# Newton chains and extra columns moved from VectorE to GpSimd, routing in two groups instead of three

## The diff under test

The Newton chains of both norms (now with a multiplication by -0.5 in place of the shift for the first guess, and with 14 operations), the score scales, the negated means and the extra columns are made by GpSimd. The first norm is done in three pieces, of tiles 0 to 3, 4 to 7 and 8 to 15. Routing has two groups of eight tiles; TensorE counts the second one after the last tile's logits. The coefficients of the softmax take three operations instead of four. Lines that are cut are signalling, renamed helpers and the old one-hot functions.

```diff
-        GROUPS = ((0, 2 * KT), (2 * KT, 3 * KT), (3 * KT, NT))
+        GROUPS = ((0, 2 * KT), (2 * KT, NT))
+        HOMES = ((0, 2 * KT), (2 * KT, 3 * KT), (3 * KT, NT))
...
+            def inverse_root(norm, a, z, to):
+
+                v, y, t = veps[:, norm, a:z], guess[:, norm, a:z], tmp[:, norm, a:z]
+                link(pool.tensor_scalar(v, mv[:, norm, a:z, 1], EPS, None, ALU.add))
+                link(pool.tensor_scalar(y.bitcast(I32), v.bitcast(I32), -0.5, float(RSQRT_MAGIC), ALU.mult, ALU.add))
+                for n in range(3):
+                    link(pool.tensor_tensor(t, y, y, ALU.mult))
+                    link(pool.tensor_tensor(t, t, v, ALU.mult))
+                    link(pool.tensor_scalar(t, t, -0.5, 1.5, ALU.mult, ALU.add))
+                    link(pool.tensor_tensor(y if n < 2 else to, y, t, ALU.mult))
+
+            def score_scales(a, z):
+                inverse_root(0, a, z, guess[:, 0, a:z])
+                link(pool.tensor_scalar(nesc[:, a:z], guess[:, 0, a:z], -scale, None, ALU.mult))
+                pool.tensor_scalar(esc[:, a:z], guess[:, 0, a:z], scale, None, ALU.mult).then_inc(s_esc, 1)
+
+
+            pool.wait_ge(s_sd, 1)
+            score_scales(0, KT)
+            pool.wait_ge(s_st, 1)
+            score_scales(KT, 2 * KT)
...
+            pool.wait_ge(s_sd, 2)
+            score_scales(2 * KT, NT)
+            pool.wait_ge(s_tg, 1)
+            for c, by in enumerate((-1.0, -root)):
+                last = pool.tensor_scalar(mean2[:, c, :], mv[:, 0, :, 0], mean_add[:, 0:1], by, ALU.add, ALU.mult)
+            last.then_inc(s_m2, 1)
             split_low(pool, 0)
...
+            pool.wait_ge(s_sq, NT)
+            inverse_root(1, 0, NT, rstd[:, :])
+            pool.tensor_tensor(extra[:, :, 2 * TOP_K + 1], mean2[:, 0, :], rstd[:, :], ALU.mult)
+            pool.tensor_copy(extra[:, :, 2 * TOP_K], rstd[:, :])
+            pool.wait_ge(s_tp, B + 1)
+            link(pool.tensor_tensor(gap[:, :], top[:, :, 0], top[:, :, 1], ALU.subtract))
+            pool.tensor_tensor(gap[:, :], gap[:, :], rstd[:, :], ALU.mult).then_inc(s_gap, 1)
+            pool.tensor_copy(extra[:, :, TOP_K:2 * TOP_K], index[:, :, 0:TOP_K]).then_inc(s_norm, 1)
...
+                if i == 0:
+                    act.wait_ge(s_m2, 1)
...
-                if i == NT - 2:
-                    count(1)
             route(NT - 1)
             place(0)
-            place(1)
             warm(bank[3], 4)
-            count(2)
+            count(1)
...
-            def guessed(norm, a, z):
-
-                v, y = veps[:, norm, a:z], guess[:, norm, a:z]
-                link(dve.tensor_scalar(v, mv[:, norm, a:z, 1], EPS, None, ALU.add))
-                link(dve.tensor_scalar(y.bitcast(I32), v.bitcast(I32), 1, None, ALU.arith_shift_right))
-                return dve.tensor_scalar(y.bitcast(I32), y.bitcast(I32), -1.0, float(RSQRT_MAGIC), ALU.mult, ALU.add)
-
-            def squared(norm, a, z):
-                return dve.tensor_tensor(tmp[:, norm, a:z], guess[:, norm, a:z], guess[:, norm, a:z], ALU.mult)
-
-            def error(norm, a, z):
-                return dve.scalar_tensor_tensor(out=tmp[:, norm, a:z], in0=tmp[:, norm, a:z], scalar=-0.5,
-                                                in1=veps[:, norm, a:z], op0=ALU.mult, op1=ALU.mult)
-
-            def better(norm, a, z, to=None):
-                return dve.scalar_tensor_tensor(out=guess[:, norm, a:z] if to is None else to, in0=tmp[:, norm, a:z],
-                                                scalar=1.5, in1=guess[:, norm, a:z], op0=ALU.add, op1=ALU.mult)
...
+                dve.wait_ge(s_esc, min(b, 2) + 1)
                 dve.tensor_tensor(ebi[:, i:i + 1], smax[:, i:i + 1], nesc[:, i:i + 1], ALU.mult).then_inc(s_eb, 1)
...
-                link(dve.tensor_scalar(lv, smax[:, a:z], ALL_MASKED, None, ALU.is_gt))
+                step(dve.tensor_scalar(lv, smax[:, a:z], ALL_MASKED, tgates[:, 0:1], ALU.is_gt, ALU.mult))
                 dve.wait_ge(s_e, z)
-                link(dve.tensor_tensor(cf, esum[:, a:z], lv, ALU.mult))
-                link(dve.reciprocal(cf, cf))
-                dve.scalar_tensor_tensor(out=cf, in0=cf, scalar=tgates[:, 0:1], in1=lv, op0=ALU.mult,
-                                         op1=ALU.mult).then_inc(s_coef, 1)
+                link(dve.reciprocal(cf, esum[:, a:z]))
+                dve.tensor_tensor(cf, cf, lv, ALU.mult).then_inc(s_coef, 1)
...
-            link(last)
-            score_scales(0, KT)
-            dve.wait_ge(s_esc, 1)
+            last.then_inc(s_sd, 1)
+            dve.wait_ge(s_sd, 1)
...
-            link(last)
+            last.then_inc(s_sd, 1)
+            dve.wait_ge(s_sd, 2)
             dve.wait_ge(s_st, 1)
-            score_scales(KT, NT)
-            dve.wait_ge(s_esc, 2)
             dve.wait_ge(s_tg, 1)
-            for c, by in enumerate((-1.0, -root)):
-                step(dve.tensor_scalar(mean2[:, c, :], mv[:, 0, :, 0], mean_add[:, 0:1], by, ALU.add, ALU.mult))
             dve.wait_ge(s_cm, 1)
...
-                onehots(0, i)
-            top2(*GROUPS[1])
+                onehots(i)
+            top2(2 * KT, 3 * KT)
+            top2(3 * KT, NT - 1)
+            top2(NT - 1, NT)
             choose(*GROUPS[1])
             low_quarter(dve, 4, 2)
             low_quarter(dve, 4, 3)
-            locate(1)
-
-            dve.wait_ge(s_sq, NT)
-            at = step(guessed(1, 0, NT))
-            for n, i in enumerate(range(*GROUPS[1])):
-                if n >= 3:
-                    onehots(1, i)
-                    continue
-                onehot_lane(1, i, 0)
-                need(at)
-                at = step(squared(1, 0, NT))
-                onehot_column(1, i, 0)
-                need(at)
-                at = step(error(1, 0, NT))
-                onehot_lane(1, i, 1)
-                need(at)
-                at = step(better(1, 0, NT, rstd[:, :] if n == 2 else None))
-                onehot_column(1, i, 1).then_inc(s_oh, 1)
-            norm_at = at
-            top2(NT - KT, NT - 1)
-            top2(NT - 1, NT)
-            choose(*GROUPS[2])
-
-
-            gap_at = step(dve.tensor_tensor(gap[:, :], top[:, :, 0], top[:, :, 1], ALU.subtract))
-            step(dve.tensor_copy(extra[:, :, TOP_K:2 * TOP_K], index[:, :, 0:TOP_K]))
-            need(norm_at)
-            dve.tensor_tensor(extra[:, :, 2 * TOP_K + 1], mean2[:, 0, :], rstd[:, :], ALU.mult)
-            dve.tensor_copy(extra[:, :, 2 * TOP_K], rstd[:, :]).then_inc(s_norm, 1)
-            need(gap_at)
-            dve.tensor_tensor(gap[:, :], gap[:, :], rstd[:, :], ALU.mult).then_inc(s_gap, 1)
-
-
-            a, z = GROUPS[2]
-            dve.wait_ge(s_rank, 3)
+
+
+            a, z = GROUPS[1]
+            dve.wait_ge(s_rank, 2)
...
-            onehots(2, a)
-            onehots(2, a + 1)
-            dve.wait_ge(s_tile, 1)
-            tile_at = step(dve.tensor_copy(column_tile[:, :], ps_tile))
-            onehots(2, a + 2)
-            need(tile_at)
-            dve.tensor_scalar(column_sel[:, :], tile_row[:, :], column_tile[:, 0:1], None, ALU.is_equal).then_inc(s_sel, 1)
-            onehots(2, a + 3)
-            dve.wait_ge(s_sl, 3)
+            for i in range(a, z):
+                if i == z - 4:
+                    dve.wait_ge(s_tile, 1)
+                    tile_at = step(dve.tensor_copy(column_tile[:, :], ps_tile))
+                if i == z - 2:
+                    need(tile_at)
+                    dve.tensor_scalar(column_sel[:, :], tile_row[:, :], column_tile[:, 0:1], None,
+                                      ALU.is_equal).then_inc(s_sel, 1)
+                onehots(i)
+            dve.wait_ge(s_sl, 2)
```

More of the change, by code:

```diff
@@ L178, in gated_attention_moe, with onehot @@
         wslot = sb("wslot", [P, TILES])
-        GROUPS = ((0, 2 * KT), (2 * KT, 3 * KT), (3 * KT, NT))
+        GROUPS = ((0, 2 * KT), (2 * KT, NT))
+        HOMES = ((0, 2 * KT), (2 * KT, 3 * KT), (3 * KT, NT))
         r_onehots = (region[:, ROW_BUFS * ROW:ROW_BUFS * ROW + 4 * S], onehots_2, r_y[:, 0:TOP_K * KT * P])
-        def onehot(g, which, i, c):
-            a, z = GROUPS[g]
-            t = r_onehots[g].bitcast(F16)
+        def onehot(which, i, c):
+            home = max(0, i // KT - 1)
+            a, z = HOMES[home]
+            t = r_onehots[home].bitcast(F16)
             at = (which * (z - a) * TOP_K + (i - a) * TOP_K + c) * P
@@ L231, in gated_attention_moe @@
         s_am = sem("second_batch_means_made")
+        s_sd = sem("statistics_made")
+        s_m2 = sem("x1_means_ready")
         s_st = sem("second_batch_statistics_made")
@@ L412, in _ @@
             last.then_inc(s_hi[0], 1)
-            pool.wait_ge(s_esc, 2)
+            pool.wait_ge(s_sd, 2)
[4 more added lines that the diff above has]
+            last.then_inc(s_m2, 1)
             split_low(pool, 0)
@@ L790, in count @@
                     pe.wait_ge(s_t2, NT)
-                if g < 2:
                     warm(bank[3], 5)
```

(15 more changed lines are left out.)

## The computation

```python
q, k = ctx @ Wq.T + bq, ctx @ Wk.T + bk           # per batch, 512 x 128
scores = (q @ k.T) * 128 ** -0.5 * layernorm(x)   # elementwise, 512 x 512
x1 = x + tanh(g_xattn) * softmax(masked(scores))
n = layernorm(x1)                                 # mean and 1 / sqrt(variance + eps)
logits = n @ w_gate                               # 8 experts
top_logits, top_idx = top_k(logits, 2)
weights = softmax(top_logits)
# each token goes to its 2 experts:
y = sum(weights * ((silu(n @ wi_0[e]) * (n @ wi_1[e])) @ wo[e]))
out = x1 + tanh(g_ffn) * y
```

## Where the time went without the edit

| what | value |
| --- | --- |
| median time | 312.96 us |
| profiled execution, its time | 314.8 us |
| profiled execution, its span | 313.0 us |
| TensorE matmul busy | 279.9 us (89%) |
| VectorE busy | 219.0 us (70%) |
| ScalarE busy | 178.3 us (57%) |
| GpSimd busy | 135.1 us (43%) |
| first gather issued by GpSimd | 105.18 us after the span's start |

### Its profile

One profiled execution on the slowest core, in us unless ns is written; L12 is line 12 of the kernel. 1 busy time (PEld: TensorE's weight loads), 2 busy tenths in 40 slices (PEclk: granted clock), 3 DMA queues, 4 the chain that ended last, 5 costly groups with the idle time before them and its releaser, 6 DMA issues.

```text
span 313.0 us, 5522 instructions
## 1 busy us (share of the span) xinstructions
PE 279.9 (89%) x1341; PEld 205.2 (66%) x1341; DVE 219.0 (70%) x637; ACT 178.3 (57%) x389; POOL 135.1 (43%) x129
## 2 busy tenths in 40 slices
PE   7778779999775769999999999999999999999970
PEld 3232235756673247888888888888888888888740
DVE  0869999889979895676676766767667667676520
ACT  2693678985558244466465564664655646556530
POOL 8102754340000441546545555465464554634431
PEclk9995799976955599999999999999999999999996
DMA  5999987566972341464564764744655555565310
GB/s 177 356 364 348 348 272 270 197 208 228 328 285 103 69 129 49 70 127 80 104 112 87 133 98 102 121 90 102 110 100 109 92 111 93 94 128 67 39 24 0
DMA packets 31822, 46.36 MB, mean 148 GB/s; under 512 B 5868, under 2 KB 16880, under 8 KB 31792
## 3 DMA queue, kind: packets, MB, share of 16 engines
q0 software_dynamic: 9008, 19.32, 32.4%
q1 hardware_dynamic: 19760, 26.54, 25.1%
q10 hardware_dynamic: 3024, 0.15, 0.5%
HBM read 28.62 MB, written 19.21 MB: 153 GB/s over the span
## 4 chain that ended last, share of the span: by engine, by line
PE 76%; DVE 12%; DMA 3%; ACT 3%; issue 3%; POOLq 1%; SPq 1%; DVEq 0%; ACTq 0%
PE bank L891 35%; PE bank L917 17%; PE bank L872 5%; PE bank L738 3%; DMA region<-in_mask_SxS_bk_dram 3%; PE bank L701 3%; PE bank L901 3%; PE bank L778 2%; PE bank L765 2%; DVE region L1081 2%; DVE stats L971 2%; DVE region L1078 1%; PE bank L748 1%; DVE before_hi L1004 1%; PE bank L747 1%
## 5 line engine op out<-in xcount | busy, mean ns | idle before, releaser
L445 POOL DMA_INDIRECT out_dram<-y_sb,slot_row x39 | 63.4, 1626 | 84.1 <-ACT y_sb L665 52.5
L1278 DVE TENSOR_TENSOR wo_lo<-wo_sb,wo_hi 128x512 fp32r<-128x512 f32 x76 | 49.2, 689 | 45.2 <-ACT wo_hi L650 44.9
L650 ACT ACTIVATE wo_hi<-wo_sb 128x512 fp32r x76 | 43.8, 624 | 45.2 <-PE bank L917 38.5
L437 POOL DMA_INDIRECT xg<-normed_rows,slot_row x39 | 40.4, 1035 | 50.9 <-DVE slot_row L1220 35.7
L891 PE MATMUL bank<-wi_hi,xgT_hi 128*128 x156 | 45.7, 414 | 0.9 <-ACT xgT_hi L633 0.9
L891 PE MATMUL bank<-wi_lo,xgT_hi 128*128 x156 | 42.8, 396 | 0.0
L891 PE MATMUL bank<-wi_hi,xgT_lo 128*128 x156 | 42.5, 393 | 0.0
L640 ACT ACTIVATE gate<-bank 128x256 f32<-128x256 f32 x39 | 14.9, 383 | 39.7 <-PE bank L891 39.7
L891 PEld LDWEIGHTS bank<-wi_lo,xgT_hi 128*128 128x128 f32 x156 | 29.4, 189 | 6.9
L891 PEld LDWEIGHTS bank<-wi_hi,xgT_lo 128*128 128x128 f32 x156 | 29.3, 188 | 6.7
L891 PEld LDWEIGHTS bank<-wi_hi,xgT_hi 128*128 128x128 f32 x156 | 26.5, 189 | 4.7 <-issue 1.1
(11 more groups left out here) (160 smaller groups left out, 466.4 us busy)
## 6 DMA issues: line engine op xcount, KB each, us to landing
wi_sb<-in_L_ffn_wi_dram SPq DMA_DIRECT2D x16, 512.0 KB, 8.9
normed_rows<-wo_sb SPq DMA_DIRECT2D x4, 1024.0 KB, 4.3
out_dram<-wo_sb SPq DMA_DIRECT2D x4, 1024.0 KB, 8.1
wo_sb<-in_L_ffn_wo_dram SPq DMA_DIRECT2D x8, 512.0 KB, 8.5
wo_sb<-in_x_dram SPq DMA_DIRECT2D x3, 1024.0 KB, 10.2
before_hi<-in_ctx_dram SPq DMA_DIRECT2D x4, 256.0 KB, 9.9
wo_sb<-in_x_dram SPq DMA_DIRECT2D x2, 512.0 KB, 7.3
xg<-normed_rows,slot_row POOLq DMA_INDIRECT x39, 4.1
```

The lines of the kernel that those rows point to most:

```text
L437: pool.indirect_dma_start(xg[:, q, :], None, rows, bass.IndirectOffsetOnAxis(ap=slot_row[:, j:j + 1], axis=0)).then_inc(s_g[q], 16)
L445: pool.indirect_dma_start(out, bass.IndirectOffsetOnAxis(ap=slot_row[:, j:j + 1], axis=0), y_sb[:, j % 2, :], None, bounds_check=tokens - ...
L650: act.activation(wo_hi[:, c, :], wo_sb[:, bass.ds(e, 1), c, :].rearrange("p a d -> p (a d)"), ACT.Copy).then_inc(s_woh, 1)
L1278: dve.tensor_tensor(wo_lo[:, c, :], wo_sb[:, bass.ds(e, 1), c, :].rearrange("p a d -> p (a d)"), wo_hi[:, c, :], ALU.subtract).then_inc(s_ ...
```

## Expected

Attention and routing up to 105 us precede a TensorE-bound expert loop of about 208 us, so only an earlier first gather pays. 3.3 + 4.5 + 0.4 - 0.7 = 7.5 us gained: 305.5 us, range 302 to 310.5.

## Measured

Run time went up by 1.8%.

The changed kernel took 319.15 us (median of 4 executions, 318.77 to 319.27), the kernel before 313.5 us beside it: ratio 1.0175, 95% interval 1.0112 to 1.0237, so 1.75% slower. Ratios and intervals here leave out executions that lie more than 1.5% above the fastest one of the same kernel; medians and ranges hold all. The loss is one outcome of a spread, and the document has to explain both.

The account below looks back on a forecast made before the run.

Parts of the forecast that it names:

- the first norm's move: Before the second batch's scores: Newton chain and means go from VectorE to GpSimd; 4.1 us off, counted as 3.3.
- routing: Two-group routing: ScalarE's wait goes, last ranks picked at 90.8 instead of 98.72, tail grows; net 4.5 us earlier.
- the shorter coefficients: Softmax coefficients in three operations instead of four: some 0.4 us gained.
- what VectorE would lose to GpSimd: Deduction in the sum: VectorE may lose about 0.7 us to GpSimd.
- The wait of 5.26 us: ScalarE's wait for the last token tile, behind TensorE's count of the second group: claimed to go.
- the 3.9 forecast: First group's one-hots (86.9 us) to last ranks (90.8): top-2 and choice of eight tiles about 2.6, count 1.3.
- The longer tail: Routing's end, 98.72 to 103.80 us before: four more tiles of one-hots add 3.1 us, wider operands 0.3.
- GpSimd's chain: Second norm: about 19 dependent steps at 0.3 us, about 6 us, hidden behind a variance ending some 5 us earlier.
- The forecast's rival: Dependent GpSimd steps cost about 1 us each, first gather 4 us later, 317 us; slower by over 1%: 0.06.

## Looking back

### Why the prediction was wrong

The forecast was 305.5 us, 7.5 us faster, in a range of 302 to 310.5; measured were 319.15 us beside 313.5. Its sum was 3.3 us for the first norm's move, 4.5 for routing and 0.4 for the shorter coefficients, less 0.7 for what VectorE would lose to GpSimd. It had no term for TensorE's clock, that is, it put the clock at nothing without a reason. That and the 0.7 us are the steps that failed.

**The main cause** of the measured loss is TensorE's clock. In the changed kernel's profile TensorE waited 2.38 us for VectorE ahead of tile 12's scores; its granted clock went from 1.00 to 0.50 and stayed there from 52 to 86 us, through the rest of the attention stage. From VectorE's score product of tile 10 to the first ranks of routing it took 35.70 us instead of 27.16, a loss of 8.54 us, against 4.3 us in the whole span. A pair of runs showed it. With GpSimd's work reordered so that TensorE did not wait there, the clock stayed full to about 66 us, that stretch took 26.34 us and the kernel 309.1 us; with a wait of 2.34 us alone put back into it, the clock was at half for 20 us, the stretch took 37.21 us and the kernel 318.19 us (317.38 to 319.08 in three executions, 311.31 in the fourth). With eleven matmuls on zeros put ahead of tile 12's scores the kernel took 310.33 us, but in its profile there was no idle stretch at that place, so this run does not show that filling one helps. Nor is every wait followed by half clock. In the kernel before TensorE waited 1.84 us, and the clock stayed at 1.00 until 62 us:

```profile
42.22 1.10 PE L738 MATMUL bank<-region 128*128 128x512 f32 x2 [1.84 <-DVE before_hi L1004]
```

The Trainium skill, "TensorE: Matmul & The Clock Gate", Part 1, says that the default state is throttled and activity releases the throttle. The trace agrees in so far as the clock fell behind the idle stretch; it differs in that TensorE, busy without a gap from 54 to 84 us, did not get the clock back, and the measurement decides.

**What made TensorE wait** is the other step that failed, that VectorE would lose about 0.7 us to GpSimd. VectorE lost most of its lead instead. The early stretch gained what was forecast for the first norm's move (3.3 us forecast; tile 0 to tile 4 took 3.36 us less), and by tile 6 VectorE was 8.0 us ahead of the kernel before; at tile 10 it was 1.9 us ahead. GpSimd had the chains to do first and reached its weight split at 36.55 us, when VectorE had already passed several of the points that pace it; ten subtractions then ran back to back to 49.93 us. Beside them three of VectorE's operations whose operands all lie in SBUF (the on-chip memory that GpSimd works in, too) took 1.05 instead of 0.16 us, 1.31 instead of 0.22 and 1.85 instead of 0.77. With the subtractions replaced by writing zeros (the low weight parts of four experts are then missing) the same operations took 0.16, 0.22 and 0.75 us. The Trainium skill, "SBUF — State Buffer", section "SBUF: two separate sides", says that VectorE and GpSimd share a port pair under an exclusive lock, and that a VectorE operation with two SBUF inputs blocks only against a GpSimd operation that reads SBUF. The trace agrees: the score product, which reads PSUM, kept its 0.73 us throughout, and the writing of zeros, which reads nothing, lengthened nothing. The kernel before had such delays in its rows, among them this one, the same operation that takes 0.74 us where nothing disturbs it:

```profile
39.56 1.86 DVE L1028 SCALAR_TENSOR_TENSOR wo_sb<-before_hi,coef,wo_sb 128x512 f32<-128x512 f32 x1
```

The forecast did allow for a disturbance (3.3 us counted of some 4.1, and the 0.7), but read neither size from such a row, and did not see that the subtractions would come as one block.

**Routing** was to give 4.5 us and gave 1.8 (from the first ranks to the copy of the slot matrix 22.54 us instead of 24.34). The wait of 5.26 us for the last token tile's copy did go. But from the first group's last one-hot (93.4 us) to the second group's ranks (100.34) it took 6.9 us instead of the 3.9 forecast. Two dependences were overlooked: the last tile's logits wait for the top-2 of tiles 8 to 11, so VectorE waited 1.25 us for them, and in TensorE's order 16 placing matmuls (1.87 us) and four filler matmuls (1.84 us) stand ahead of the second count, nearly all at half clock. The longer tail was sized rightly: 8.30 us from the last pick to the slots, 5.08 before, 3.2 more where 3.4 was forecast. The shorter coefficients took 0.53 us a batch where the four operations had taken 0.87, undisturbed in both; no run shows how much of that, 0.4 us in the forecast, reached the first gather.

**GpSimd's chain** was sized rightly: 0.29 us a step where 0.3 was assumed, 93.04 to 99.3 us in all. It began behind a variance that ended no earlier than before, since the attention stage was late; still the first gather waited for the slots. The forecast's rival, steps of about 1 us, did not come true, and the loss came by a way that the forecast did not name.

**How firm the loss is.** It is not in every execution. The unaltered change ran 308.48 to 318.05 us in a second set and 308.54 to 319.96 us in a third (medians 312.11 and 314.7, beside 314.85 and 313.95 of the kernel before). Over the three sets the medians are 314.8 us and 314.1 us, a difference that the spread hides: on the whole the change is shown neither to gain nor to lose. VectorE's hold-up and an idle stretch of TensorE behind it were in all three profiles (2.38 us ahead of tile 12's scores in the first, 1.39 and 1.38 us ahead of tile 10's in the others); the half clock behind it lasted 34 us in the first and about 10 in the others. Those two executions took 313.21 and 314.81 us, no better than the kernel before. The third set's ratio of 0.986 (0.981 to 0.992) rests on its four quickest executions, 308.54 to 311.01 us. None of these was profiled; of their clock only the mean is known (0.924 to 0.935, against 0.900 to 0.904 in that set's three longest). Why the clock comes back after 10 us in one execution and after 34 in another stays open, as does why all four executions of the first set took 319 us; the later sets ran on different chips, and no run tells the chip from chance.

### What to carry to other kernels

Work moved to an idle engine delays that engine's other work, and a queue that was paced to fall between a neighbour's operations then runs as a block beside them: read in the rows which operations grow while the two overlap, and move the block, too (four subtractions moved took the same change to 309.1 us). An engine that is made faster can starve the next one for a moment; on TensorE two idle microseconds cost up to 9 here, so look at the granted clock behind every new wait. Where single executions spread by more than the effect, one set of four is no verdict (319.15 us in one set here, 314.8 over three).

### What was not expected of the hardware

TensorE stayed at half clock for some 34 us although the windows show it busy for 3.00 of 3.00 us from 54 us on. In two other executions of the same program it was back at 1.00 after about 10 us, most of it such work. In the kernel before the clock fell near 62 us although no row there shows TensorE waiting (3.00 of 3.00 us busy in every window from 45 to 69 us). So an idle stretch is neither always followed by half clock nor always ahead of it.

Single executions of the kernel before spread from 311.88 to 323.24 us, with mean granted clocks from 0.885 to 0.922. In two profiles, with the zeros ahead of tile 12's scores and with the first norm back on VectorE, the clock fell as early as 12.3 to 12.8 us, beside a wait for the mask of 0.50 and 1.26 us, and tile 0 to tile 4 took 20.72 and 23.83 us. Waits of 1.16 and 1.30 us at that place in two other profiles left the clock at 1.00, so what brings the early fall stays open.
